# Side tasks of a selective-scan kernel set to new places among its 64 scan steps

## Chip, cores and metric

The kernel runs on one core of a Trainium2 chip. Its metric is the device time of one execution in microseconds (us), of which the median of several runs counts. In the tables and rows PE is TensorE, DVE is VectorE, ACT is ScalarE, POOL is GpSimd, and SP issues the DMAs.

## What is computed

The input is x of 2 batches, 1024 tokens and 128 features. Four residual blocks follow one another, each on the layer norm of the x before it; with the shapes left out the reference is

```python
x = x + attn_a(layernorm(x))     # selective scan (Mamba)
x = x + layernorm(x) @ sign(W).T # FFN with signs for weights
x = x + attn_b(layernorm(x))     # gated linear recurrence
x = x + layernorm(x) @ sign(W).T

def attn_a(x):
    x_in, res = split(x @ in_proj_w + in_proj_b)           # 256 channels each
    xc = silu(conv_b + causal_conv4(x_in, conv_w))
    d_raw, Bm, Cm = split(xc @ x_proj_w + x_proj_b, 3)     # 16 each
    delta = softplus(d_raw @ dt_proj_w + dt_proj_b)
    # for each channel and each of 16 states n, over time:
    h = exp(delta * A[n]) * h + (delta * xc) * Bm[n]
    y = sum_n h * Cm[n] + xc * D_skip
    return y * silu(res) @ out_proj_w + out_proj_b

def attn_b(x):
    xn = rms_norm(x) * split_scale
    K = sigmoid(xn @ W_K); u, gi, go = split(xn @ W_ugg, 3)
    s = linear_scan(decay=shift(K), u * sigmoid(gi) * (1 - K))
    return s * sigmoid(go) @ W_out
```

## The kernel before

The tokens are cut into four chunks of 512 (two per batch). For each chunk the scan over time is done for one state n after another, so there are 64 **steps** s = 16 * chunk + n. Channels lie on partitions in two halves of 128, and a step has two halves:

- ACT makes `dA`, the decay exponentials of both halves (L796), and `bxT`, the products of u and B with tokens on partitions (four instructions, L786; every sixteenth step POOL does it, L576).
- PE turns `bxT` into channel order in a PSUM bank `bx` (the "turn", L1101). Every step with n = 0 has no turn: POOL makes its products in SBUF (`bxd`, L567).
- DVE scans each half (`hst`, L1071), one instruction per half.
- POOL multiplies each half by C (`hC`, L586); the last steps but one, 61 and 63, are done by DVE (L1079).
- PE adds `hC` up over the 16 states in the banks `yT`, turned to tokens (L1281, called "red"), four steps behind the scan.

Buffers tie the engines: ACT may be four turned steps ahead of PE (`N_BXT = 4`) and six steps ahead of DVE's scans (`N_DA = 6`); PE's turns use three banks, so a turn waits for the scan three halves earlier; `hC` has four buffers, so POOL waits for red of four steps before; and DVE waits for `hC` of four steps before.

Everything else is a **side task** with a short name. Stage 1 prepares a chunk for its scan: `stats`, `xlnp`, `xlnT` (layer norm and turn), `xc0/xc1` and `res0/res1` (convolution with in_proj, and gate, 512-column matmuls on PE), `xh`, `rh` (their evictions by ACT, with a Tanh behind the second half), `xc`, `sres` (DVE), `proj`, `pj`, `dt`, `sp`, `exp`, `ln`, `c1`, `soft`, `delta` (softplus; `soft` is POOL's, `delta` is followed by u on DVE), `bT`, `uTp`, `uT` (u and B turned). Chunk 0 has two parts, so stage 1 has parts 0 and 1 (chunk 0) and 2 to 4 (chunks 1 to 3). Stage 2 does all that follows the scan of a chunk: `yev` (ACT reads the sums from `yT`), `yp`, `yg`, `op`, `x1` (out_proj, residual), `x1p`, `x1T`, `ffn1`, `x2`, `rstd2`, `xs`, `xsp`, `xsT` (norms and turn), the gates `gi`, `u`, `k`, `go` (PE) with their Tanh `tgi`, `tk`, `tgo` (ACT), `w`, `v`, `n`, `yb` (DVE), `wo`, `x3`, `x3p`, `x3T`, `ffn2`, `x4`. Its chunk 3 is cut into parts 3 and 4. A part's number stands behind a task here, as in "yev of part 1".

All five engines run their instructions in the order in which the code issues them. That order is made by one loop, which every engine goes through:

```python
def in_order(stage1, stage2, step):
    for g in range(BEGIN, END + 1):
        for p in range(len(PARTS)):
            stage2(p, stage2_at(p, g))
        for p in range(len(S1_PARTS)):
            stage1(p, stage1_at(p, g))
        step(g // 2, g % 2)
```

`S1[p]` and `S2[p]` give each task a place g in half steps, relative to the start of its chunk's scan (S1) or to its end (S2); negative places before g = 0 are the opening, and places past the last step the end. A task takes its place on all engines alike. PSUM banks for tasks are dealt out in turn in the order of places (`bank_plan`), so a bank's user waits for the reader of its user before.

Of the kernel before, what the change touches and what calls it, by code (L numbers as in the profile page):

```python
# [67 lines left out]
def turned_before(s):  # L68
# [11 lines left out]
    dict(xlnp=-231, stats=-207, xlnT=-175, res0=-167, rh0=-159, xh0=-152, xh1=-148, rstd=-130, xc1=-125,  # L80
         xc0=-116, proj=-98, dt0=-96, dt1=-96, bTp=-95, pj=-95, sp1=-95, xln=-90, xb=-74, sp0=-71, bT=-69,
         res1=-69, xc=-59, exp=-54, relu0=-54, relu1=-54, c1=-51, ln=-41, uTp0=-41, soft=-36, uTp1=-23, rh1=-21,
         delta=-17, uT0=-15, sres=-7, uT1=2),
    dict(xlnT=-169, xh0=-138, xh1=-126, xlnp=-118, xc0=-112, xc1=-110, rstd=-109, proj=-82, stats=-74, dt0=-73,
         res0=-71, xln=-70, dt1=-67, res1=-64, xc=-57, pj=-52, xb=-50, sp0=-42, relu0=-36, relu1=-34, sp1=-33,
         rh0=-31, c1=-28, exp=-25, ln=-22, rh1=-21, soft=-21, bTp=-15, uTp0=-13, delta=-12, uT0=-6, bT=-4,
         uTp1=-2, sres=0, uT1=2),
    dict(stats=-89, xlnp=-85, xln=-83, xc0=-80, rstd=-56, xlnT=-56, res0=-46, xb=-31, xc1=-29, res1=-28,
         xh0=-28, rh0=-27, xc=-27, proj=-25, xh1=-25, rh1=-24, sres=-24, pj=-23, dt0=-22, dt1=-22, bTp=-21,
         c1=-20, exp=-20, soft=-20, sp0=-20, sp1=-20, bT=-17, delta=-11, ln=-10, uTp0=-9, uTp1=-2, uT0=1,  # L90
         uT1=1),
    dict(xln=-86, xb=-60, xlnp=-53, res0=-32, xlnT=-32, xc0=-31, rh0=-29, xc1=-27, xh0=-23, res1=-22, xh1=-22,
         xc=-21, rstd=-20, proj=-18, rh1=-18, pj=-16, sres=-16, dt0=-14, dt1=-14, bTp=-13, soft=-13, c1=-12,
         exp=-12, sp0=-12, sp1=-12, bT=-11, ln=-11, delta=-9, uTp0=-5, uT0=-1, uTp1=-1, uT1=0, stats=6),
# [4 lines left out]
S2 = (
    dict(yg=8, yp=8, yev=10, op=14, rstd1=14, x1=14, x1p=15, ffn1=16, rstd2=17, x1T=17, x2=17, xsp=20, xs=21,  # L100
         gi0=24, gi1=24, k1=24, xsT=25, u0=26, w0=26, k0=27, tgi0=27, tgi1=27, u1=27, v1=27, w1=27, tk1=28,
         v0=28, go1=30, tk0=30, go0=31, n1=31, tgo1=31, base=32, tgo0=32, n0=34, yb0=35, yb1=36, wo=38, x3=40,
         rstd3=41, x3p=46, ffn2=47, x4=47, x3T=48),
    dict(yg=10, yp=10, yev=11, op=12, x1=14, rstd1=15, x1p=15, rstd2=17, x2=17, ffn1=18, x1T=18, gi1=29, k0=29,
         xsp=29, tgi1=30, tk0=30, xs=30, xsT=30, gi0=32, go1=33, go0=34, k1=34, tgi0=34, u0=34, w0=34, v0=35,
         tgo1=36, u1=36, n0=37, tk1=39, v1=39, w1=39, yb0=39, n1=41, tgo0=41, yb1=42, wo=44, x3=44, base=45,
         x3p=45, rstd3=46, ffn2=48, x3T=52, x4=53),
# [1204 lines left out]
```

## Time and profile before

| what | value |
| --- | --- |
| median of 3 runs (lowest, highest) | 325.87 us (325.55, 328.27) |
| the profiled execution, as timed | 329.51 us |
| its span, first to last instruction | 327.8 us |
| granted TensorE clock, mean | 0.938 |
| busy: PE, DVE, ACT, POOL | 271.0, 273.0, 269.7, 253.7 us |
| first scan starts, last scan ends | 36.91, 290.15 us |

The profiled execution took 3.64 us more than the median; a change is worked out within the span and then taken from the median. The span has three stretches: the opening up to the first scan, the 64 steps, and the end in which the last chunk's stage 2 is finished. Busy time counts instructions in flight, and neighbours overlap by some 0.1 us, so the start of the next instruction tells more than the end of the one before.

### The profile page before, as it was taken

Reading aid. Unit: us, or ns where it says so; the run is one execution under the profiler, and the core shown is the slowest. Engines: PE = TensorE matmul, PEld = TensorE weight load, DVE = VectorE, ACT = ScalarE, POOL = GpSimd, SP = SyncE. Lnnn points to the kernel's source line nnn. Section 1 sums busy time; section 2 is a strip of 40 time slices with the busy share of each in tenths; the row PEclk is TensorE's granted clock in tenths of the full one; section 3 lists DMA queues with packets and bytes.
Section 4 is the critical chain, followed back from the end, with each engine's and each line's share of the span. In section 5 each row is a group of like instructions: output and inputs, shape, how many; then the busy total and the mean of one; then the engine's idle time right before and its main releaser. Section 6 shows DMA issues by size and latency. Waiting matters only on the chain. (4 is left out here: it accounts for less than half of the span.)

```text
span 327.8 us, 5277 instructions
## 1 busy us (share of the span) xinstructions
PE 271.0 (83%) x1650; PEld 208.0 (63%) x1650; DVE 273.0 (83%) x433; ACT 269.7 (82%) x545; POOL 253.7 (77%) x231
## 2 busy tenths in 40 slices
...
PEclk9899879798799999589999998998997999999999
...
GB/s 217 131 4 184 112 0 0 131 0 155 112 32 130 126 3 58 113 0 115 15 9 121 128 5 145 23 0 130 31 98 126 5 58 136 2 0 0 3 2 64
DMA packets 9487, 22.32 MB, mean 68 GB/s; under 512 B 1322, under 2 KB 6420, under 8 KB 7412
## 3 DMA queue, kind: packets, MB, share of 16 engines
...
q8 instruction: 13, 0.21, 0.3%
...
## 5 line engine op out<-in xcount | busy, mean ns | idle before, releaser
L586 POOL TENSOR_TENSOR hC<-hst,crep 128x512 f32<-128x512 f32 x124 | 176.4, 1452 | 20.4 <-DVE hst L1071 13.2
L786 ACT ACTIVATE bxT<-uT,bT 128x256 f32<-128x256 f32 x224 | 95.0, 498 | 0.0
L1101 PE MATMUL bx<-ident,bxT 128*128 128x128 f32 x480 | 69.7, 289 | 24.7 <-ACT bxT L786 17.7
L796 ACT ACTIVATE dA<-delta,aneg 128x512 f32<-128x512 f32 x128 | 84.7, 713 | 0.0
L1101 PEld LDWEIGHTS bx<-ident,bxT 128*128 128x128 f32 x480 | 57.2, 148 | 41.8 <-ACT bxT L786 27.1
L1071 DVE TENSOR_TENSOR_SCAN hst<-dA,hst,bx 128x512 f32<-128x512 f32 x60 | 73.0, 1263 | 11.4 <-ACT dA L796 5.5
L1071 DVE TENSOR_TENSOR_SCAN hst<-dA,bx 128x512 f32<-128x512 f32 x60 | 69.3, 1201 | 14.2 <-PE bx L1101 10.1
L1281 PE MATMUL yT<-ident,hC 128*128 128x128 f32 x512 | 70.7, 285 | 1.2 <-ACT ysb L737 1.1
L1281 PEld LDWEIGHTS yT<-ident,hC 128*128 128x128 f32 x512 | 62.4, 148 | 6.5 <-issue 4.0
L1207 PE MATMUL side<-xT,wkg 128*128 128x512 f32 (+1 forms) x64 | 29.8, 578 | 3.6 <-ACT xT L719 1.8
L1146 PE MATMUL side<-xlnT,wtap 128*128 128x512 f32 (+1 forms) x64 | 26.9, 562 | 0.0
L475 POOL TENSOR_SCALAR ve<-mv 128x4 f32<-128x4 f32 (+1 forms) x19 | 4.3, 225 | 28.5 <-DVE mv L860 27.8
L478 POOL TENSOR_TENSOR rstd<-ve,powers 128x4 f32<-128x4 f32 (+2 forms) x19 | 20.3, 1066 | 1.6
L857 DVE BATCH_NORM_STATS2 st<-xt 128x6 f32<-128x128 f32 x64 | 14.2, 281 | 5.4 <-DMA xt<-in_L_attn_a_x_dram 4.9
L1146 PEld LDWEIGHTS side<-xlnT,wtap 128*128 128x128 f32 x64 | 12.7, 208 | 8.9 <-issue 8.1
L1207 PEld LDWEIGHTS side<-xT,wkg 128*128 128x128 f32 x64 | 11.1, 198 | 10.5 <-issue 7.3
L514 POOL TENSOR_TENSOR delta<-scc,delta 128x1024 f32<-128x1024 f32 (+1 forms) x4 | 8.8, 2197 | 10.3 <-DVE delta L909 10.3
L719 ACT ACTIVATE xT<-side 128x512 f32<-128x512 f32 (+1 forms) x10 | 5.5, 547 | 13.4 <-PE side L1101 13.4
L600 ACT ACT_TABLE_LOAD x9 | 11.5, 1283 | 2.0 <-PEq L1302 1.7
L1108 PE MATMUL side<-ident 128*128 128x128 f32 x78 | 10.9, 301 | 1.6 <-POOL ident L461 1.6
L1108 PEld LDWEIGHTS side<-ident 128*128 128x128 f32 x78 | 10.0, 157 | 2.2 <-POOL ident L461 1.6
L1114 PE MATMUL side<-opw,yg 128*128 128x128 f32 x56 | 8.2, 305 | 3.4 <-issue 3.4
...
## 6 DMA issues: line engine op xcount, KB each, us to landing
...
```

The source lines that it names most:

```text
L478: nc.gpsimd.tensor_tensor(rstd[i][:, 0:n, j0:j1], ve[i][:, 0:n, j0:j1], powers[:, 0:n, j0:j1], ALU.pow).then_inc(s_rstd[norm_place(i)], 1)
L586: nc.gpsimd.tensor_tensor(hC[:, s % N_HC, h], states(s)[:, h], crep[:, q % N_CREP, s % PER_CREP, :], ALU.mult).then_inc(hc_done, 1)
L600: act.preload_act_table_set(name)
L786: last = nc.scalar.activation(bxT[:, t % N_BXT, j, :], uT[:, par, j, :], ACT.Copy, scale=bT[:, par, j, n:n + 1])
L796: nc.scalar.activation(dA[:, s % N_DA, h, :], delta[:, par, h, :], ACT.Exp, scale=aneg[:, h, n:n + 1]).then_inc(dA_done, 1)
L857: nc.vector.bn_stats(st[i][:, j, :], src[:, j, :]).then_inc(s_bst[norm_place(i)], 1)
L1071: nc.vector.tensor_tensor_scan(out=states(s)[:, h, :], data0=dA[:, s % N_DA, h, :], data1=src, initial=0.0 if first else kept(s, h), op0=A ...
L1101: last = nc.tensor.transpose(bank[:, j * 128:(j + 1) * 128], src[:, j, :], ident[:, :])
L1108: nc.tensor.transpose(bank[:, 0:128], ident[:, :], ident[:, :])
L1146: last = nc.tensor.matmul(bank[:, 0:n], wtap[:, t, h * 128:(h + 1) * 128], xlnT[:, t0 + t:t1 + t], start=(t == 0), stop=(t == KC - 1))
L1207: nc.tensor.matmul(bank[:, 0:t1 - t0], wkg[:, lo:lo + 128], xT[:, t0:t1], start=True, stop=True).then_inc(ready[h], 1)
L1281: last = nc.tensor.matmul(yT[q][:, j * DI + h * 128:j * DI + (h + 1) * 128], hC[:, r % N_HC, h, t:t + 128], ident[:, :], is_transpose=True ...
```

## The change

The two tables get other places. Which instructions there are, and how many, stays the same; so do SP's order and every wait but one: `rh` of chunk 0 on ACT now waits for the bias `hrb` (`s_bias`), since its first half stands ahead of the task that covered it before. The places of the last tasks of each dictionary go with the rest. Two lines of the table and the new wait:

```diff
-    dict(xlnp=-231, stats=-207, xlnT=-175, res0=-167, rh0=-159, xh0=-152, xh1=-148, rstd=-130, xc1=-125,
...
+    dict(stats=-277, res0=-248, xlnp=-248, xlnT=-183, rh0=-148, xc1=-140, xh0=-136, xh1=-136, pj=-119, xln=-117,
...
                         if c:
                             act.wait_ge(s_sres, p)
                             act.wait_ge(s_delta, p)
+                        else:
+                            act.wait_ge(s_bias, 1)
                         half, tanh = gate_scratch(c)
```

ACT around the first `dA` (the last instruction of the opening that the first scan needs), before; `sca` is `xh`; `sres` and `yg` are `rh` and its Tanh; `scc` and `scd` are `exp` and `ln`:

```order
L662 ACTIVATE sres<-yT,hrb 128x256
L703 ACTIVATE scc<-scc 128x2x256
L629 ACTIVATE xlnT<-xlnT 128x3
L635 ACTIVATE xlnT<-side 128x512
L706 ACTIVATE scd<-scc 128x2x256
L619 ACTIVATE xln<-xt,rstd 128x128 x4
L662 ACTIVATE sres<-side,hrb 128x256
L600 ACT_TABLE_LOAD
L670 ACTIVATE yg<-sres 128x2x256
L662 ACTIVATE sres<-side,hrb 128x256
L670 ACTIVATE yg<-sres 128x2x256
L710 ACTIVATE uT<-yT 128x512
```

The next rows there are `bT`, the first `dA`, `uT`, `bxT` of step 1, `dA` of step 1 and only then `xh0` of part 2 (L645). The same place after the change:

```order
L708 ACTIVATE scd<-scc 128x2x256
L664 ACTIVATE sres<-side,hrb 128x256
L600 ACT_TABLE_LOAD
L672 ACTIVATE yg<-sres 128x2x256
L712 ACTIVATE uT<-side 128x512
L664 ACTIVATE sres<-side,hrb 128x256
L672 ACTIVATE yg<-sres 128x2x256
L645 ACTIVATE sca<-yT,hcb 128x512
L798 ACTIVATE dA<-delta,aneg 128x512 x2
L712 ACTIVATE uT<-yT 128x512
L645 ACTIVATE sca<-yT,hcb 128x512
L653 ACTIVATE scd<-sca 128x1024
```

`xh0` of part 2 has moved ahead of the first `dA`, and `xh1` with its Tanh ahead of `bxT` of step 1.

PE around step 31, before; L1146 are the convolution's matmuls `xc0` and `xc1` of part 4, L1281 red, `bx` turns, L1207 gates:

```order
L1207 MATMUL side<-xT,wkg 128x512
L1101 MATMUL bx<-ident,bxT 128x128 x8
L1207 MATMUL side<-xT,wkg 128x512
L1193 MATMUL side<-ident,u 128x128 x4
L1146 MATMUL side<-xlnT,wtap 128x512 x4
L1281 MATMUL yT<-ident,hC 128x128 x16
L1101 MATMUL bx<-ident,bxT 128x128 x8
L1281 MATMUL yT<-ident,hC 128x128 x8
L1146 MATMUL side<-xlnT,wtap 128x512 x4
L1101 MATMUL bx<-ident,bxT 128x128 x8
```

and after:

```order
L1209 MATMUL side<-xT,wkg 128x512 x3
L1195 MATMUL side<-ident,u 128x128 x4
L1103 MATMUL bx<-ident,bxT 128x128 x8
L1209 MATMUL side<-xT,wkg 128x512
L1148 MATMUL side<-xlnT,wtap 128x512 x8
L1283 MATMUL yT<-ident,hC 128x128 x16
L1103 MATMUL bx<-ident,bxT 128x128 x8
```

Both halves of the convolution of part 4 now stand together between the turn of step 31 and red of step 27.

ACT around `yev` of part 1 (`ysb`), after, where before it stood behind `bxT` of step 37, one step later:

```order
L645 ACTIVATE sca<-side,hcb 128x512
L798 ACTIVATE dA<-delta,aneg 128x512 x2
L645 ACTIVATE sca<-side,hcb 128x512
L653 ACTIVATE scd<-sca 128x1024
L788 ACTIVATE bxT<-uT,bT 128x256 x4
L739 ACTIVATE ysb<-yT 128x512 x2
L798 ACTIVATE dA<-delta,aneg 128x512 x2
```

Here `yev` follows `bxT` of step 36 and stands ahead of `dA` of step 36.

## Rows read from the trace of the kernel before

**Rows 1.** The page's part 2: clock granted to TensorE in 40 slices.

```profile
PEclk9899879798799999589999998998997999999999
```

**Rows 2.** Busy time by stretch: us, then PE, PEld, DVE, ACT, POOL, clock, DMA.

```profile
0.00:36.90 36.90, 31.08 (x142) 21.82 (x142) 21.95 (x72) 20.88 (x45) 12.04 (x28) 0.95 0.47 144
36.90:160.00 123.10, 100.44 (x586) 75.44 (x586) 99.33 (x101) 118.80 (x233) 111.98 (x83) 0.89 0.19 66
236.40:290.20 53.80, 43.84 (x314) 36.62 (x313) 53.31 (x80) 44.00 (x93) 49.01 (x45) 0.97 0.21 69
290.20:327.80 37.60, 29.92 (x199) 24.63 (x197) 29.87 (x95) 13.50 (x34) 10.76 (x21) 1.00 0.05 15
```

**Rows 3.** The same view, from `dA` of step 0 to that of step 49.

```profile
35.86:231.56 195.70, 163.08 (x982) 122.85 (x982) 165.09 (x188) 187.48 (x368) 177.01 (x136) 0.91 0.18 65
```

**Rows 4.** Timeline of ACT in the steps: start, us, what, idle before and releaser.

```profile
47.02 0.69 ACT L645 ACTIVATE sca<-side,hcb 128x512 f32<-128x512 f32 x1 [0.82 <-PE side L1146]
107.46 1.09 ACT L737 ACTIVATE ysb<-yT 128x512 f32<-128x512 f32 x2 [1.59 <-PE yT L1281]
130.72 0.69 ACT L697 ACTIVATE scc<-side,vec 128x512 f32<-128x512 f32 x1 [0.64 <-PE side L1184]
193.72 0.60 ACT L719 ACTIVATE xT<-side 128x512 f32<-128x512 f32 x1 [1.08 <-PE side L1101]
221.72 0.60 ACT L729 ACTIVATE tgi<-side 128x512 f32<-128x512 f32 x1 [0.86 <-PE side L1207]
223.32 0.60 ACT L729 ACTIVATE kb<-side 128x512 f32<-128x512 f32 x1 [1.00 <-PE side L1207]
```

**Rows 5.** Timeline of ACT in the opening: `pj`, `exp` of part 1, first `dA`.

```profile
24.65 0.47 ACT L677 ACTIVATE pj<-side,xpb 48x256 f32<-48x256 f32 x1 [0.56 <-PE side L1168]
28.50 0.63 ACT L703 ACTIVATE scc<-scc 128x512 f32<-128x512 f32 x1
32.39 1.28 ACT L600 ACT_TABLE_LOAD   x1
35.86 1.33 ACT L796 ACTIVATE dA<-delta,aneg 128x512 f32<-128x512 f32 x2
40.54 0.67 ACT L645 ACTIVATE sca<-yT,hcb 128x512 f32<-128x512 f32 x1
```

**Rows 6.** Timeline of DVE from u of part 0 to step 2.

```profile
30.22 1.65 DVE L932 TENSOR_TENSOR u<-delta,xc 128x512 f32<-128x512 f32 x1
34.17 0.69 DVE L932 TENSOR_TENSOR u<-delta,xc 128x512 f32<-128x512 f32 x1
36.91 2.33 DVE L1071 TENSOR_TENSOR_SCAN hst<-dA,bxd 128x512 f32<-128x512 f32 x2
48.38 1.22 DVE L1071 TENSOR_TENSOR_SCAN hst<-dA,bx 128x512 f32<-128x512 f32 x1 [5.37 <-PE bx L1101]
```

**Rows 7.** Timeline of DVE: `v1`, `v0` of part 0; delta of part 4; steps 47, 49.

```profile
154.67 2.79 DVE L1012 SCALAR_TENSOR_TENSOR tgi<-kb,tgi 128x512 f32<-128x512 f32 x1
...
158.57 0.66 DVE L1012 SCALAR_TENSOR_TENSOR tgi<-kb,tgi 128x512 f32<-128x512 f32 x1
...
217.47 2.29 DVE L926 TENSOR_TENSOR delta<-delta,scd 128x1024 f32<-128x1024 f32 x1 [2.46 <-POOL delta L520]
227.36 2.33 DVE L1071 TENSOR_TENSOR_SCAN hst<-dA,bx 128x512 f32<-128x512 f32 x2 [2.04 <-PE bx L1101]
235.19 1.28 DVE L1071 TENSOR_TENSOR_SCAN hst<-dA,hst,bx 128x512 f32<-128x512 f32 x1 [1.04 <-PE bx L1101]
```

**Rows 8.** Busy time by stretch, around steps 30 to 37 (columns as in rows 2).

```profile
152.10:174.20 22.10, 20.78 (x118) 14.24 (x117) 21.99 (x20) 21.95 (x46) 17.92 (x13) 1.00 0.24 87
155.11:180.22 25.11, 23.38 (x146) 17.08 (x143) 25.11 (x23) 25.00 (x53) 20.93 (x14) 1.00 0.15 55
```

**Rows 9.** The same view: `xc1` of part 2, and `xc0` of part 4.

```profile
41.20:47.00 5.80, 5.80 (x11) 2.48 (x10) 1.82 (x2) 5.00 (x12) 5.25 (x5) 0.62 0.00 0
162.20:166.00 3.80, 3.80 (x14) 1.83 (x12) 3.80 (x4) 3.80 (x9) 0.81 (x1) 1.00 0.00 0
```

**Rows 10.** Timeline of POOL: `hC` of step 31.

```profile
166.91 5.56 POOL L586 TENSOR_TENSOR hC<-hst,crep 128x512 f32<-128x512 f32 x3 [3.90 <-PE yT L1281]
```

**Rows 11.** Timeline of the end: DVE's two longest idle times, ACT's `xsT` of part 4.

```profile
303.27 0.61 DVE L978 SCALAR_TENSOR_TENSOR xt<-bx,rstd,xt 128x128 f32<-128x128 f32 x2 [1.61 <-PE bx L1120]
...
311.10 0.42 DVE L1003 SCALAR_TENSOR_TENSOR tgi<-tgi,bx 128x256 f32<-128x256 f32 x1 [1.96 <-ACT tgi L729]
...
313.43 0.38 ACT L719 ACTIVATE xT<-bx 128x256 f32<-128x256 f32 x1 [0.54 <-PE bx L1101]
```

**Rows 12.** Timeline of POOL: its last `hC` of the scan.

```profile
283.07 7.17 POOL L586 TENSOR_TENSOR hC<-hst,crep 128x512 f32<-128x512 f32 x5
```

**Rows 13.** Busy time from `hC` of step 36 to that of step 60 (columns as in rows 2).

```profile
182.84:285.29 102.45, 83.43 (x566) 66.82 (x566) 94.14 (x133) 93.20 (x189) 95.40 (x85) 0.95 0.21 71
```

More of the change, by code:

```diff
@@ L79 @@
 S1 = (
-    dict(xlnp=-231, stats=-207, xlnT=-175, res0=-167, rh0=-159, xh0=-152, xh1=-148, rstd=-130, xc1=-125,
[L81 to L94, printed above, removed]
@@ L95 @@
-    dict(xln=-49, xlnp=-47, xlnT=-44, res0=-42, rh0=-38, xc0=-33, xc1=-28, xc=-27, xh0=-27, res1=-25, xh1=-25,
-         proj=-22, rh1=-21, pj=-19, bTp=-18, bT=-15, sres=-15, stats=-15, dt1=-14, dt0=-12, soft=-10, c1=-9,
-         exp=-9, ln=-9, sp0=-9, sp1=-9, delta=-5, uTp0=-3, uTp1=-3, uT0=-1, uT1=1, xb=3, rstd=8),
+    dict(stats=-277, res0=-248, xlnp=-248, xlnT=-183, rh0=-148, xc1=-140, xh0=-136, xh1=-136, pj=-119, xln=-117,
+         sp0=-113, xc0=-111, sp1=-101, xc=-101, bT=-98, proj=-94, dt0=-93, dt1=-87, rstd=-85, bTp=-76, exp=-76,
+         ln=-62, relu0=-58, relu1=-57, c1=-50, res1=-46, soft=-46, uTp0=-26, delta=-16, rh1=-13, uT0=-11,
+         uT1=-11, xb=-9, uTp1=-7, sres=-6),
```

54 lines of the change are left out of this document (34 added, 20 removed).

## The prediction

> **What bounds the kernel now.** The table of stretches comes first [rows 2]. In the steps up to 160 us ACT is busy for 118.8 of 123.1 us, POOL for 112.0 and DVE for 99.3: ACT feeds the scans and sets the pace. From 236.4 to 290.2 us DVE is busy for 53.3 of 53.8 us and ACT for 44.0: there DVE's own queue is the bound. The handover is near step 49, whose scan starts at 235.19 [rows 7]; after it DVE has no idle time worth naming until the end of the kernel. So three things can move the time: when ACT brings the scans to step 49, how much of DVE's side work is done by then, and what idles in the end.
>
> For ACT, the stretch from its first `dA` (35.86) to that of step 49 (231.56) is 195.70 us long and busy for 187.48 [rows 3]: 8.2 us are idle. The timeline shows where: it waits for PE, in `xh1` of part 2 (0.82), `yev` of part 0 (1.59), `sp` of part 3 (0.64, and 0.45 just before), `x1T` of part 1 (1.08), the gates of part 1 (0.86, 1.00, and 0.42 for their `xsT`) [rows 4]. That is what a better order could give back on ACT, and no more. DVE's waits before the handover fall on the same places, and some are its own: 5.37 us at step 2 for a turn that stands behind a convolution on PE [rows 6], 2.46 for POOL's `soft`, 2.04 and 1.04 for turns at steps 47 and 49 [rows 7].
>
> **The change, stretch by stretch.** No instruction is added, so I walk the new order with the old durations, and write down every wait that I find.
>
> *Opening.* PE now does `res0` of part 1 ahead of `bTp` and `proj`, so `pj` of part 1 slips from 24.65 [rows 5] to about 25.25. Of the `dt` pair the second half stands first, and six warm-up transposes then lie between the two; ACT's `sp` waits some 0.8 us for them. `exp` of part 1 thus ends near 30.7 where it ended at 29.1 (28.50 plus 0.63). Behind it stand `xln`, `bT`, `ln`, `rh`, the table load of 1.28, two Tanhs, `uT`, `rh`, and now also `xh0` of part 2 (0.67) [rows 5]: the first `dA` starts at about 37.3 instead of 35.86. DVE waits for the first Tanh at 35.2, and has then `sres`, delta, u and its product with B, a copy and `sres` to do, 3.6 us: the first scan starts at 38.8, against 36.91 [rows 6]. I count +1.9 us here. In this u of part 0 took 1.65 us beside POOL's `soft` and that of part 1, of the same shape, 0.69 alone [rows 6]; I take the short one for both and for the product behind it, since POOL's `soft` now comes after them. The Trainium skill (SBUF — State Buffer, Who interferes with whom) says that a DVE instruction with two SBUF inputs and a GpSimd one that reads SBUF exclude each other; the row agrees. By a view in which the 1.65 belonged to the instruction itself, this sum would be 1.9 higher and the forecast 325.3. The new wait for the bias costs nothing: ACT stood idle there.
>
> *To step 30.* The convolution of part 2 now runs on PE before the first turn, so steps 2 and 3 don't stand behind it: DVE's 5.37 us and ACT's 0.82 go. `yev` of part 0 comes later against red of step 15, since `xc1` of part 3 has moved from ahead of it to steps earlier; ACT's 1.59 go. `sp` of part 3 stands behind `dA` and `bxT`, so its 0.64 and 0.45 go. I find no new wait of over 0.3 us. ACT's work from `dA` of step 0 to that of step 30 grows by 0.5 (gate Tanhs of part 0 that stood behind it). With 0.3 us idle in place of 4.3, `dA` of step 30 starts at 153.1; it was 155.11. But DVE then has four gate operations (`w`, `v`) still to do that stood before step 30, 4.6 us with their durations of before. At the same state of work it is 0.7 us ahead. So the opening's 1.9 us are repaid, and 0.7 more.
>
> *Steps 30 to 36.* All eight gate operations of part 0 now follow step 30. From `w0` to step 34 the trace holds 22.1 us of unbroken DVE work [rows 8], with both halves of step 29 in it (2.5), so the new row from step 30 to 34 takes 19.6: step 34 starts at 173.5 and its first half is done at 174.7. `yev` of part 1 stands one step earlier on ACT than before. From `dA` of step 30 to `yev` ACT took 25.1 us [rows 8]; without `tk0`, `base` and one step's pair, which stood in it, 19.4 remain, so ACT arrives at 172.5. But red of step 31 stands behind the turn of step 35, whose bank is free only when the first half of step 34 is scanned: 174.7, and 0.6 for the turn and 1.0 for red make 176.3. Here ACT waits 3.7 us, a wait that wasn't there, and what it had gained is gone: `dA` of step 36 starts at 177.2 (177.39 before, by the same view), DVE's step 36 at 182.4 with 0.8 us more work done (181.57 before). The gain stands at zero.
>
> PE's two convolutions of part 4 stand together behind the turn of step 31. At 3.6 us each [rows 9] they end at 165.6, red of step 27 at 166.5, and POOL's `hC` of step 31, which waits for it, starts when it did (166.91, after 3.90 idle [rows 10]). DVE's gate operations cover this: it comes to step 33 at 170.7, and the turn is made by 169. If that cover were short, DVE would wait for the turn, and POOL with it.
>
> *Steps 36 to 49.* The waits of 1.08, 0.42, 0.86 and 1.00 [rows 4] go: `xs` of part 1 has been pulled ahead of step 45, and gates and `tk` lie apart. New are 1.5 us for `xs`, as POOL's `rstd2` is now done only near 210.7, and 0.8 for the first gate. ACT's `dA` of step 49 starts where it did, near 231.5. DVE, which waited 2.46, 2.04 and 1.04 here [rows 7], waits for the turn of step 44 (3.0, behind `xsp`) and for `dA` of steps 45 and 46 (2.6) instead; no turn stands behind a gate that waits for ACT. I get step 49 at 234.3, 0.9 earlier, with `v0` and `w1` of part 1 (1.8 us by their rows' length in this stretch) done. Together −2.7 us.
>
> *To the last scan.* DVE is full, and moves among its own tasks change nothing. One arrival is close: `tgo1` of part 1 comes to DVE at 255.0 and is wanted at 255.05. −2.7 stays.
>
> *End.* `w1` and `w0` of part 2 now follow the last scan, and u for `w0` comes from PE only after red of step 60: DVE waits 0.6. `x3` of part 2 fills the 1.61 us that DVE stood idle, and part 4's `xs` no longer waits behind it, so its `xsT` comes at 312.85, 0.6 before the row's 313.43 [rows 11]. PE's nine gates behind it then stand in an order in which DVE's last `yb` takes 8.2 us from there, against 7.5 before (another 1.96 idle goes, but in the middle). Net +0.6 and −0.4: the end starts 2.7 us early and is 0.2 longer.
>
> Sum: −0.7 to step 30, +0.7 to step 36, −2.7 to step 49, +0.2 in the end, so −2.5 us of the span's 327.77. The traced execution was timed at 329.51, 3.64 above the median; taken from the median, 325.87 − 2.5 gives **323.4**.
>
> **Rivals.** First, *a larger gain*: the 3.7 us wait of ACT at `yev` need not come. It rests on DVE's slow gate row, in which `v1` took 2.79 us beside POOL while its equal `v0` took 0.66 [rows 7]. In the new order POOL stands idle for red of step 27 (some 4 us [rows 10]) just when DVE does `v` and `n` of part 0. Then these run short, DVE is up to 3.1 us earlier at step 34, and the gain is kept: 320.3. The rule on SBUF above speaks for this one: it takes the length from the neighbour and not from the instruction. Against it stands that POOL has three `hC` to do before it stops.
>
> Second, *no change*: POOL is the bound behind the scenes. It is busy for 49.0 of the 53.8 us of the last stretch [rows 2], and its last `hC` ends at 290.24 (283.07 plus 7.17 [rows 12]), a tenth of a us after DVE's last scan. Delta and gate operations are moved but not fewer, so it pays the same contention; if its idle time from step 36 to step 60 (102.45 us less 95.40 busy, 7.1 [rows 13]) grows by the 2 us that it gains before, red of step 62 comes when it did: 325.9.
>
> Third, *slower*: PE's double convolution at step 31 runs at the lower clock. In the trace `xc1` of part 2 took 5.75 us, with a granted clock of 0.62 over 41.2 to 47.0, against 3.60 at 1.00 [rows 9]; the page shows dips to 5 or 7 tenths in five slices of 40 [rows 1]. Two at that pace last 11.5 us instead of 7.2: red of step 27 ends 4.3 us late, POOL's `hC` of step 31 with it, and DVE waits at step 33 for a turn at 173. POOL, which had 4 us idle there already, cannot win it back: 325.9 + 4.3 − 1 for waits that it fills, 329.2. It decides from the point at which the pair takes over 9 us. For it speaks that PE waited for gates before; against it that the granted clock was 1.00 in all of 152.1 to 180.2, with PE busy for 23.4 us of the last 25.1 [rows 8], and the work there is the same.
>
> **How the numbers follow.** Chances: 0.41 for the forecast (321.5 to 325), 0.23 for the larger gain (316.5 to 321.5), 0.16 for no change (325 to 328), 0.20 for slower (328 to 333). The walk counts the waits that I looked for, and misses some, which is why the side above is given over a third. The range is 317 to 329.5: it leaves out the lowest tenth of the large gains and about two thirds of the slow cases, some 0.16. About 1% (3.3 us) can be told from no change. Faster by more than that, below 322.6, holds the large gain and a third of the forecast's width: 0.36. Slower, above 329.1, is three quarters of the slow cases: 0.15. The rest, 0.49, is within 1%.
>
> **What would show it.** In the changed kernel's profile the first scan should start at 38.8 (right within 0.7), no idle DVE should stand at step 2, `yev` of part 0 should not wait, and `dA` of step 30 should start near 153. At `yev` of part 1 ACT should wait for 2 to 5 us; with under 1 us the first rival is right. POOL's `hC` of step 31 should start near 167; over 170, with a granted clock below 0.8 at 158 to 170, is the third. Step 49 should start near 234.3, the last scan end near 286. If POOL's last `hC` ends over 2 us after DVE's last multiplication, it is the second. Wrong altogether would be the forecast if DVE stood idle after step 49 by more than 2 us.

## The result, and the profile after

The changed kernel takes 325.88 us (median of 22 executions, 322.25 to 328.22), the kernel before 327.04 in as many beside it. The medians are 1.2 us apart, the means (325.40 and 327.59) 2.2. The ratio is 0.9932, 95% interval 0.9906 to 0.9958; it is taken over the executions within 1.5% of each kernel's quickest, to which the traces of `e_mix` and `e_quiet` further down don't belong, so that only lengths of stretches and single waits are read from those two. In us the ratio means some 2.2 less, where 2.5 less were forecast. The time forecast, 323.4, did not come: it was counted from the first median, 325.87 in three executions, which lies 1.2 below that of 22. 325.88 lies in the band that the prediction gave to no change (325 to 328).

The two traces differ by more, 327.8 and 321.0 us of span, and the first thing to read is why. Executions of one kernel differ by 6 us, and the later runs give each kernel further traces: `b_again` and `b_third` are the kernel before, `a_again` is the changed one. Here each is cut at the first scan and at the scan of step 22 (columns as in [rows 2]). The trace of before that the prediction used, an execution of 329.51 us:

```profile
0.00:36.90 36.90, 31.08 (x142) 21.82 (x142) 21.95 (x72) 20.88 (x45) 12.04 (x28) 0.95 0.47 144
36.90:117.90 81.00, 65.06 (x387) 49.72 (x388) 63.94 (x55) 77.99 (x154) 72.57 (x49) 0.89 0.19 70
117.90:325.50 207.60, 174.87 (x1123) 136.46 (x1122) 187.03 (x308) 170.79 (x348) 169.05 (x155) 0.95 0.16 54
```

The third trace of before, an execution of 325.60 us:

```profile
0.00:35.50 35.50, 30.94 (x142) 21.73 (x142) 21.93 (x72) 20.86 (x45) 11.88 (x28) 1.00 0.46 150
35.50:114.70 79.20, 63.00 (x387) 48.67 (x388) 64.90 (x55) 77.97 (x154) 72.28 (x49) 0.94 0.19 71
114.70:321.60 206.90, 173.70 (x1123) 135.12 (x1121) 188.22 (x308) 170.82 (x348) 169.39 (x155) 0.96 0.16 54
```

The changed kernel, an execution of 322.76 us:

```profile
0.00:38.50 38.50, 34.10 (x150) 23.20 (x151) 20.69 (x72) 22.27 (x47) 11.18 (x28) 1.00 0.46 138
38.50:117.90 79.40, 62.82 (x390) 47.75 (x389) 63.65 (x64) 78.95 (x156) 71.07 (x50) 0.91 0.20 71
117.90:318.90 201.00, 170.33 (x1114) 134.51 (x1112) 179.96 (x298) 168.56 (x344) 164.06 (x154) 0.97 0.16 55
```

And its second trace, an execution of 325.60 us, near its median:

```profile
0.00:39.90 39.90, 35.30 (x150) 24.00 (x151) 21.33 (x72) 22.24 (x47) 10.86 (x28) 0.96 0.41 133
39.90:120.80 80.90, 64.34 (x390) 49.07 (x389) 64.10 (x64) 78.99 (x156) 71.11 (x50) 0.89 0.18 70
120.80:321.60 200.80, 169.94 (x1114) 135.21 (x1112) 179.69 (x298) 168.36 (x344) 163.97 (x154) 0.97 0.15 55
```

The last stretch hardly differs between executions of a kernel: 206.9 to 207.6 before, 200.8 to 201.0 after. What differs lies ahead of step 22. So the fair pair is `b_third` (granted clock 0.958 in the mean) and the changed kernel's first (0.957), both with 1.00 up to the first scan. (`b_again` has 1.00 there, too, but was held up at step 16, as shown below.) Between them, by the exact starts of the scans, the change costs 3.0 us by the first scan and 0.2 up to step 22, and gives back 6.1 behind it: −2.8, close to the 2.2 of the means. The pair of the prediction's trace and the changed kernel's first would overstate it by 4 us: the former came 1.4 us later to its first scan, with a clock of 0.95 for 1.00, took 1.8 longer up to step 22, with 0.89 for 0.94, and 0.7 longer behind it.

The rows of the changed kernel that answer to those of before follow. Its clock by slices, to [rows 1]:

```profile
PEclk9999977959999999979999999979797999999999
```

From `dA` of step 0 to that of step 49, to [rows 3]:

```profile
37.07:228.15 191.08, 157.13 (x977) 118.15 (x976) 160.39 (x193) 187.52 (x369) 170.30 (x135) 0.95 0.19 67
```

ACT's idle time there is 3.6 us against 8.2, with the same work (187.5). `b_third` has 192.67 us for the same stretch, busy for 187.44, so 5.2 idle (`b_again` 9.0): of the waits in [rows 4] some belonged to the execution. DVE at the first scan (`sres`, step 0), at the gate row of part 0 (`v0`, `v1`; step 32, first half; `n0`, `n1`; step 32, second half; `yb1` and a copy), and at step 49, to [rows 6, 7]:

```profile
34.40 1.39 DVE L896 SCALAR_TENSOR_TENSOR sres<-yg,sres 128x512 f32<-128x512 f32 x1 [1.86 <-ACT yg L672]
...
38.56 2.33 DVE L1073 TENSOR_TENSOR_SCAN hst<-dA,bxd 128x512 f32<-128x512 f32 x2
...
159.47 1.27 DVE L1014 SCALAR_TENSOR_TENSOR tgi<-kb,tgi 128x512 f32<-128x512 f32 x2
160.66 1.22 DVE L1073 TENSOR_TENSOR_SCAN hst<-dA,bxd 128x512 f32<-128x512 f32 x1
161.79 2.32 DVE L1023 TENSOR_TENSOR_SCAN tgi<-kb,tgi 128x512 f32<-128x512 f32 x2
164.02 1.20 DVE L1073 TENSOR_TENSOR_SCAN hst<-dA,bxd 128x512 f32<-128x512 f32 x1
165.14 0.67 DVE L1029 SCALAR_TENSOR_TENSOR tgo<-tgo,tgi 128x512 f32<-128x512 f32 x1
165.72 0.17 DVE L1036 COPY scar<-tgi 128x2 f32<-128x2 f32 x1
...
229.09 2.45 DVE L1073 TENSOR_TENSOR_SCAN hst<-dA,hst,bx 128x512 f32<-128x512 f32 x2 [0.65 <-PE bx L1103]
```

POOL at `hC` of step 31, to [rows 10], and ACT at `yev` of part 1:

```profile
166.35 4.21 POOL L586 TENSOR_TENSOR hC<-hst,crep 128x512 f32<-128x512 f32 x3 [6.93 <-PE yT L1283]
```

```profile
173.29 1.09 ACT L739 ACTIVATE ysb<-yT 128x512 f32<-128x512 f32 x2 [0.71 <-PE yT L1283]
```

The reader is to see that POOL stands idle from 159.4 to 166.35, and that everything DVE does in just that time is short: `v0` and `v1` take 1.27 us together, where `v1` alone took 2.79 [rows 7]. And ACT waits 0.71 us at `yev`, not the 3.7 of the prediction. The end runs from the last multiplication of DVE (284.40) to 318.81, 34.4 us; before it was 34.1 in both traces.

### The profile page after: what moved, and what is told of

Same layout as the page of the kernel before. It is cut to its first block, busy times and chain, and to the rows that moved or that the text cites. A ratio compares the mean times of both kernels' runs of the same rounds, so it can differ in the third digit from the quotient of the medians.

```text
span 321.0 us, 5281 instructions
## 1 busy us (share of the span) xinstructions
PE 267.2 (83%) x1650; PEld 205.5 (64%) x1650; DVE 264.3 (82%) x433; ACT 269.8 (84%) x545; POOL 246.3 (77%) x231
## 4 chain that ended last, share of the span: by engine, by line
ACT 27%; PE 22%; issue 7%; DVE 6%; POOLq 0%; DVEq 0%; ACTq 0%; POOL 0%
ACT bxT L788 10%; ACT dA L798 9%; PE side L1209 6%; PE bx L1103 4%; PE yT L1283 4%; DVE hst L1073 2%; PE side L1116 2%; PE side L1148 2%; ACT xs L752 1%; PE side L1110 1%; DVE tgi L1023 1%; ACT scc L699 1%; ACT sca L700 1%; DVE st L859 1%; ACT scc L705 1%
## 5 line engine op out<-in xcount | busy, mean ns | idle before, releaser
L586 POOL TENSOR_TENSOR hC<-hst,crep 128x512 f32<-128x512 f32 x124 | 170.3, 1408 | 19.5 <-PE yT L1283 11.4
L1103 PE MATMUL bx<-ident,bxT 128*128 128x128 f32 x480 | 71.7, 292 | 32.4 <-ACT bxT L788 23.9
L1209 PE MATMUL side<-xT,wkg 128*128 128x512 f32 (+1 forms) x62 | 27.5, 550 | 0.9 <-ACT xT L721 0.5
L1148 PE MATMUL side<-xlnT,wtap 128*128 128x512 f32 (+1 forms) x56 | 20.5, 506 | 0.0
L1148 PEld LDWEIGHTS side<-xlnT,wtap 128*128 128x128 f32 x56 | 10.2, 189 | 6.4 <-issue 5.4
L1209 PEld LDWEIGHTS side<-xT,wkg 128*128 128x128 f32 x62 | 10.4, 195 | 5.5 <-issue 4.4
L1148 PE MATMUL yT<-xlnT,wtap 128*128 128x512 f32 (+1 forms) x24 | 9.4, 528 | 0.8 <-issue 0.8
```

The source lines that it names most:

```text
L586: nc.gpsimd.tensor_tensor(hC[:, s % N_HC, h], states(s)[:, h], crep[:, q % N_CREP, s % PER_CREP, :], ALU.mult).then_inc(hc_done, 1)
L1103: last = nc.tensor.transpose(bank[:, j * 128:(j + 1) * 128], src[:, j, :], ident[:, :])
L1148: last = nc.tensor.matmul(bank[:, 0:n], wtap[:, t, h * 128:(h + 1) * 128], xlnT[:, t0 + t:t1 + t], start=(t == 0), stop=(t == KC - 1))
L1209: nc.tensor.matmul(bank[:, 0:t1 - t0], wkg[:, lo:lo + 128], xT[:, t0:t1], start=True, stop=True).then_inc(ready[h], 1)
```

## The experiments

Ratios are to the kernel before.

**The opening alone** (`e_open`), against the kernel before:

```diff
-    dict(xlnp=-231, stats=-207, xlnT=-175, res0=-167, rh0=-159, xh0=-152, xh1=-148, rstd=-130, xc1=-125,
...
+    dict(stats=-277, res0=-248, xlnp=-248, xlnT=-183, rh0=-148, xc1=-140, xh0=-136, xh1=-136, pj=-119, xln=-117,
...
-         c1=-20, exp=-20, soft=-20, sp0=-20, sp1=-20, bT=-17, delta=-11, ln=-10, uTp0=-9, uTp1=-2, uT0=1,
...
+         c1=-18, exp=-18, soft=-18, sp1=-18, delta=-14, ln=-14, bTp=-13, uTp0=-11, bT=-6, uT0=-6, uTp1=-1,
```

> The kernel before with the new places of parts 0 to 2 of stage 1 (chunks 0 and 1) and the new wait; uTp1 and uT1 of part 2 stay near their old places. Theory: the opening is a cost. The first scan starts 1.5 to 2 us later than in the kernel before (near 38.5), the 5.37 us of idle DVE at step 2 go, and ACT, which sets the pace, is still 1 to 2 us behind at its dA of step 16 (before 92.10). As nothing later is changed, the time is 1 to 2 us above the kernel before: ratio 1.002 to 1.007. Rival: the opening is where the gain comes from, since the idle DVE at step 2 is gone and the idle ACT there too; then dA of step 16 stands at 91.5 or earlier and the ratio is 0.993 to 0.997.

Measured: 1.0142 (1.0091 to 1.0193), 4.7 us slower, over twice what was expected. Its trace, of its quickest execution:

```profile
38.40:118.30 79.90, 61.69 (x380) 48.48 (x379) 63.58 (x55) 76.88 (x152) 71.23 (x49) 0.89 0.19 71
118.30:325.90 207.60, 173.59 (x1123) 134.68 (x1122) 186.63 (x308) 170.79 (x348) 169.04 (x155) 0.96 0.15 54
```

Step 22 comes at 118.35, 3.6 us behind `b_third`, and the rest is as long as before (207.6). The opening is a loss of its own; the idle DVE at step 2 is gone, and that does not repay it.

**The old opening with all the rest new** (`e_rest`; parts 0 to 2 of S1 from before in the changed kernel):

```diff
-    dict(stats=-277, res0=-248, xlnp=-248, xlnT=-183, rh0=-148, xc1=-140, xh0=-136, xh1=-136, pj=-119, xln=-117,
...
+    dict(xlnp=-231, stats=-207, xlnT=-175, res0=-167, rh0=-159, xh0=-152, xh1=-148, rstd=-130, xc1=-125,
...
```

> The changed kernel with the old places of parts 0 to 2 of stage 1; all places from chunk 2 on and all of stage 2 are the new ones. Theory: the opening is a cost, so without it the kernel gains what the new opening loses: 1 to 2 us below the changed kernel, ratio to the kernel before 0.986 to 0.990, its first scan near 36.9 with the idle DVE at step 2 back, dA of step 16 near 92. Rival: the gain comes from the opening; then this kernel is at 0.998 to 1.003.

1.0467 (1.0413 to 1.0520), far from both. PE's timeline at `xc1` of part 3:

```profile
111.87 2.07 PE L1148 MATMUL side<-xlnT,wtap 128*128 128x512 f32 x2 [9.77 <-ACT sca L645]
```

It waited 9.77 us for a bank that `xh0` of part 3 had to read first: by the table, `uTp1` of part 2 now stood between `xc0` and `xc1` of part 3 and turned the deal of the three banks by one. The trial told nothing of the opening.

**The same with the bank order mended** (`e_old_open`), with `bTp`, `bT`, `uTp` and `uT` of part 2 at the new places:

```diff
-         xh0=-28, rh0=-27, xc=-27, proj=-25, xh1=-25, rh1=-24, sres=-24, pj=-23, dt0=-22, dt1=-22, bTp=-21,
-         c1=-20, exp=-20, soft=-20, sp0=-20, sp1=-20, bT=-17, delta=-11, ln=-10, uTp0=-9, uTp1=-2, uT0=1,
-         uT1=1),
+         xh0=-28, rh0=-27, xc=-27, proj=-25, xh1=-25, rh1=-24, sres=-24, pj=-23, dt0=-22, dt1=-22, c1=-20,
+         exp=-20, soft=-20, sp0=-20, sp1=-20, bTp=-13, delta=-11, uTp0=-11, ln=-10, uTp1=-9, bT=-6, uT0=-6,
+         uT1=-5),
```

> The changed kernel with the old places of parts 0 to 2 of stage 1, but bTp, bT, uTp and uT of part 2 at the new ones, so that PE has the order of the changed kernel from step 13 on and no bank is waited for. Theory: the parts of the change add up. The opening alone cost 4.5 us (1.0142), so without it the changed kernel's 0.993 becomes 0.977 to 0.984, with steps 17 to 63 as long as in the changed kernel and no idle PE of 9.77 us. Rival: the middle's gain hangs on what the new opening has done by step 16; then the ratio is 0.990 to 1.000.

And **one move on top of it** (`e_old_xc1`), in part 2:

```diff
-    dict(stats=-89, xlnp=-85, xln=-83, xc0=-80, rstd=-56, xlnT=-56, res0=-46, xb=-31, xc1=-29, res1=-28,
+    dict(stats=-89, xlnp=-85, xln=-83, xc0=-80, rstd=-56, xlnT=-56, res0=-46, xb=-31, xc1=-31, res1=-28,
```

> The same with one move from the new opening: xc1 of part 2 on PE ahead of the turn of step 1 instead of behind it; nothing else moves on any engine. Theory: the idle DVE at step 2 is worth nothing, since ACT sets the pace there; step 2 gets its turn 3 us earlier, the turn of step 1 comes 0.5 to 1 us later, and the time is that of the kernel with the old opening within 0.7 us. Rival, as the prediction had it: the idle at step 2 and ACT's wait for xc1 are a loss, and the time is 1 to 3 us lower.

Measured: 1.0040 (1.0007 to 1.0074) and 1.0041 (1.0004 to 1.0077). Both are above the 0.990 to 1.000 of the rival, and far from the theory's 0.977 to 0.984: the parts don't add up. Yet behind step 22 `e_old_open` takes the 200.8 us of the changed kernel, with 84.4 between the first scan and step 22, where `b_third` has 79.2:

```profile
41.10:125.50 84.40, 65.57 (x401) 50.24 (x400) 62.65 (x64) 80.45 (x158) 69.22 (x50) 0.92 0.19 67
125.50:326.30 200.80, 170.18 (x1114) 134.81 (x1112) 179.98 (x298) 168.32 (x344) 163.91 (x154) 0.97 0.15 55
```

Some of the late first scan is that execution's (clock 0.88 up to it); in `e_old_xc1` it starts at 38.68 (0.96), and to step 22 it is 84.4 again. What is lost is lost early, and PE's timeline in `e_old_xc1` shows two places (convolution of part 2; `uTp0` of part 2 ahead of red of step 6), with ACT's `xln` of part 3 that holds up the first:

```profile
31.32 5.37 PE L1148 MATMUL yT<-xlnT,wtap 128*128 128x512 f32 x8 [3.87 <-issue]
...
83.06 1.09 PE L1195 MATMUL side<-ident,u 128*128 128x128 f32 x4 [3.52 <-DVE u L934]
```

```profile
27.55 1.65 ACT L619 ACTIVATE xln<-xt,rstd 128x128 f32<-128x128 f32 x4 [1.35 <-PE side L1103]
```

`xln` of part 3 has its new place (−99) in the opening, too. In the old order it falls ahead of `sp1` of part 1 and waits for PE to have read the `xln` before; `xlnT` of part 2 comes 2.7 us late, PE is idle 3.87 us, the convolution behind it takes 5.37 us (granted clock 0.79 over 30 to 38) where `b_third` has 3.67, and `uT`, which stands ahead of the first `dA` on ACT, comes late with it: `dA` starts at 37.73 instead of 34.49. So this was not the old opening. The move of `xc1` alone was worth nothing, as expected.

**The turn of u back** (`e_mix`), against `e_old_open`:

```diff
-         exp=-20, soft=-20, sp0=-20, sp1=-20, bTp=-13, delta=-11, uTp0=-11, ln=-10, uTp1=-9, bT=-6, uT0=-6,
-         uT1=-5),
...
+         c1=-20, exp=-20, soft=-20, sp0=-20, sp1=-20, bT=-17, delta=-11, ln=-10, uTp0=-9, uTp1=-7, uT0=-4,
+         uT1=-3),
```

> The old places of parts 0 to 2 of stage 1 and the new ones for all else, as in the kernel with the old opening, but with bTp, bT and uTp0 of part 2 at their old places too, and uTp1, uT0 and uT1 of part 2 at -7, -4 and -3: u then is not turned straight behind its delta, so that PE need not wait 3.5 us for it ahead of red of step 6. Theory: what the old opening lost there (POOL's idle 5.45 at step 10 and all that followed) is gone; step 22 starts within 1.5 us of where it starts in the kernel before (117.5 to 119.5), and from there to the end it takes DVE 200 to 202.5 us, as with all new places of the later parts, against 207.6: ratio 0.975 to 0.986, below the changed kernel. Rival: the loss by step 22 comes from chunk 2's preparation among the first steps and not from the turn of u; then step 22 is at 122 or later and the ratio 0.995 to 1.005.

Measured: 0.9994 (0.9954 to 1.0034). Behind step 22 it is 200.8 us once more, but step 22 stands at 126.1: PE was idle for the same 3.87 us ahead of the convolution, which took 6.32. PE's wait for u was down to 1.08 us, so the turn of u is not what was lost. The time is the rival's; of how late step 22 is, 7.5 us stand already at the first scan (43.03, `b_third` 35.53), with a clock of 0.84 up to it. The old opening with chunk 2's `xln` at its old place, too, was not tried.

**The convolution of part 2 late again** (`e_late_xc`), against the changed kernel:

```diff
-    dict(stats=-145, xln=-107, xlnT=-91, xlnp=-77, xc0=-67, rstd=-40, xc1=-39, res1=-33, xh0=-32, res0=-30,
-         xb=-30, xh1=-30, rh0=-28, xc=-28, rh1=-25, sres=-25, proj=-24, dt0=-22, dt1=-22, pj=-22, sp0=-20,
+    dict(stats=-145, xln=-107, xlnT=-91, xlnp=-77, rstd=-40, res1=-33, xc0=-31, xb=-30, xc1=-29, xh0=-28,
+         res0=-28, rh0=-28, xc=-28, xh1=-25, rh1=-25, sres=-25, proj=-24, dt0=-22, dt1=-22, pj=-22, sp0=-20,
```

> The changed kernel with the convolution of part 2 (xc0, xc1), res0 and the evictions xh0, xh1 back at about their old places, behind the first dA on ACT and around the turn of step 1 on PE; chunk 0 keeps its new places. It splits the cost of the opening. Theory: it lies in what stands ahead of the first dA, xh0 of part 2 and uTp1 of part 1 behind xc1; then the first dA comes 0.6 us or more earlier, the ratio to the kernel before is 0.980 to 0.988. Rival: it lies in the order of chunk 0 (res0 ahead of proj, dt1 ahead of dt0, exp and soft later); then this kernel stays at 0.990 to 0.997.

Measured: 1.0215 (1.0168 to 1.0261), neither. PE now waits for u with nothing to do, and the convolution follows late, its first half at a granted clock of 0.87:

```profile
38.68 1.09 PE L1195 MATMUL side<-ident,u 128*128 128x128 f32 x4 [6.19 <-DVE u L934]
39.56 1.91 PE L1161 MATMUL yT<-xlnT,win 128*128 128x512 f32 x2
41.27 4.11 PE L1148 MATMUL side<-xlnT,wtap 128*128 128x512 f32 x8
```

Over 30 to 40 us PE is busy for 3.46 and its granted clock is 0.50; the changed kernel, with the convolution there, has 9.45 and 1.00. ACT waits 2.05 us for it and 4.48 for `res0` behind it, and DVE, which has `xc` of part 2 ahead of the scan of step 2, is idle for 9.17; that scan starts at 58.57, for 46.86 in the changed kernel. In the new opening the early convolution is thus a gain; what is left to cost something is chunk 0's order, which wasn't tried by itself.

**POOL's idle time filled** (`e_fill`):

```diff
+                    if (s, half) == (30, 1):
+                        pool.wait_ge(s_wkg, 1)
+                        for i in range(3):
+                            if i:
+                                pool.wait_ge(s_spare, i)
+                            nc.gpsimd.tensor_tensor(spare[:, :], wkg[:, 0:CT], wkg[:, CT:2 * CT], ALU.mult).then_inc(s_spare, 1)
```

> The changed kernel with three more multiplications of 128x512 on POOL behind hC of step 30, of two constant tiles into a spare one that nobody reads: they fill POOL's idle 6.93 us, in which DVE does v and n of part 0. Theory of the neighbour: v0, v1, n0 and n1, which took 0.67, 0.69, 1.20 and 1.20 beside an idle POOL, take 2 us or more longer in sum, step 34 starts 2 to 3 us later, ACT waits 2.5 to 4 us at yev of part 1 instead of 0.71, and dA of step 36 is 2 to 3 us later: ratio to the kernel before 0.998 to 1.003 where the changed kernel has 0.993. Rival, the lengths belong to the instructions: the four stay at 3.8 us in sum, the wait at 0.7 and the ratio at 0.993.

Measured: 1.0112 (1.0060 to 1.0165), 1.8% above the changed kernel: more than expected, and in the direction of the neighbour. POOL (`spare`, then `hC` of step 31), DVE (`v0`, `v1`; step 32; `n0`, `n1`; step 32; `yb1` and the copy) and ACT (`yev` of part 1):

```profile
162.09 4.65 POOL L594 TENSOR_TENSOR spare<-wkg 128x512 f32<-128x512 f32 x3
169.17 4.09 POOL L587 TENSOR_TENSOR hC<-hst,crep 128x512 f32<-128x512 f32 x2 [2.44 <-PE yT L1290]
```

```profile
162.29 3.31 DVE L1021 SCALAR_TENSOR_TENSOR tgi<-kb,tgi 128x512 f32<-128x512 f32 x2
165.53 2.29 DVE L1080 TENSOR_TENSOR_SCAN hst<-dA,bxd 128x512 f32<-128x512 f32 x1
167.74 2.31 DVE L1030 TENSOR_TENSOR_SCAN tgi<-kb,tgi 128x512 f32<-128x512 f32 x2
169.97 2.23 DVE L1080 TENSOR_TENSOR_SCAN hst<-dA,bxd 128x512 f32<-128x512 f32 x1
172.12 1.69 DVE L1036 SCALAR_TENSOR_TENSOR tgo<-tgo,tgi 128x512 f32<-128x512 f32 x1
173.73 1.23 DVE L1043 COPY scar<-tgi 128x2 f32<-128x2 f32 x1
```

```profile
182.25 1.08 ACT L746 ACTIVATE ysb<-yT 128x512 f32<-128x512 f32 x2 [6.89 <-PE yT L1290]
```

`v0` and `v1` take 3.31 us for 1.27, step 32 takes 4.52 for 2.42, `yb1` 1.69 for 0.67, even a copy of two columns 1.23 for 0.17. ACT's wait grows from 0.71 to 6.89, and from step 22 to the end it takes 208.5 us instead of 201.0:

```profile
120.70:329.20 208.50, 171.53 (x1113) 136.10 (x1111) 188.16 (x298) 168.36 (x344) 169.30 (x157) 0.96 0.15 53
```

Three multiplications on an engine that was idle give the whole gain of the later parts back. It is not that they make POOL late: `hC` of step 31 starts 48.45 us after the scan of step 22, and 48.38 in the changed kernel, as it waits for PE either way. ACT, too, comes to `yev` 54.6 us after it in both. What comes later is DVE, by 4.6 us at step 34.

**Half of PE's pair undone** (`e_pair`):

```diff
-    dict(stats=-114, xln=-79, xlnp=-43, xlnT=-42, res0=-38, rh0=-36, xc0=-33, xc1=-33, xc=-27, xh0=-25,
+    dict(stats=-114, xln=-79, xlnp=-43, xlnT=-42, res0=-38, rh0=-36, xc0=-33, xc1=-28, xc=-27, xh0=-25,
```

> The changed kernel with xc1 of part 4 five half steps later, behind red of step 28, as the kernel before had it: only PE's order moves. POOL's idle time ahead of hC of step 31 then ends some 3.6 us earlier, near 163. Theory of the neighbour: n0 and n1 of part 0 now run beside hC of step 31 and take 0.5 to 2 us longer in sum, what POOL gains DVE loses, and xc1 stands ahead of the turn of step 34: ratio 0.993 to 0.997. Rival: the idle POOL was a loss; with hC of step 31 3 us earlier DVE doesn't wait 1.67 us at step 33, and the ratio is 0.988 to 0.991.

Measured: 0.9975 (0.9943 to 1.0006), some 1.4 us above the changed kernel, though the intervals overlap. POOL's idle time ends at 166.12 after 3.60 us, much as in the kernel before [rows 10]; `v` and `n` are still short (only the end of `n1` is beside `hC`), and what follows is beside `hC` and long (step 32's second half, `yb1` and its copy):

```profile
167.23 2.24 DVE L1073 TENSOR_TENSOR_SCAN hst<-dA,bxd 128x512 f32<-128x512 f32 x1
169.39 1.69 DVE L1029 SCALAR_TENSOR_TENSOR tgo<-tgo,tgi 128x512 f32<-128x512 f32 x1
171.01 1.25 DVE L1036 COPY scar<-tgi 128x2 f32<-128x2 f32 x1
```

In the changed kernel these are 1.20, 0.67 and 0.17. ACT waits 2.15 at `yev`, and the last stretch is 202.3 us. So an earlier `hC` shows no gain: what POOL wins DVE loses.

**POOL kept short in the kernel before** (`e_quiet`):

```diff
-                    nc.gpsimd.tensor_tensor(hC[:, s % N_HC, h], states(s)[:, h], crep[:, q % N_CREP, s % PER_CREP, :],
-                                            ALU.mult).then_inc(hc_done, 1)
+                    w = CT // 4 if 22 <= s <= 48 else CT
+                    nc.gpsimd.tensor_tensor(hC[:, s % N_HC, h, 0:w], states(s)[:, h, 0:w],
+                                            crep[:, q % N_CREP, s % PER_CREP, 0:w], ALU.mult).then_inc(hc_done, 1)
```

> The kernel before with POOL's hC in steps 22 to 48 on the first 128 of 512 columns; the other columns keep what stood there, so the sums over the states are left incomplete in these steps. No order changes, but POOL is busy for about a quarter as long there and DVE is beside it less. Theory: the gain of the later parts, 6.8 us from step 22 to the end, is mostly DVE's time beside POOL. Then sres of part 3, v1, n0 and yb1 of part 0 and delta of part 4 (2.19, 2.79, 2.23, 1.24 and 2.29) fall to their short lengths (1.20, 0.68, 1.19, 0.16 and 1.46), the stretch falls from 207.6 to between 199 and 204, and the ratio is 0.975 to 0.988. Rival: ACT's waits set the pace up to step 49 and DVE's long instructions are covered by them; then the stretch stays at 205.5 or more and the ratio at 0.993 to 1.000.

Measured: 0.9941 (0.9908 to 0.9974). DVE's long instructions all became short (`v1` 0.69, `yb1`'s copy 0.42), DVE was busy 9.8 us less from step 22 on (177.2 for 187.0), and that stretch took 206.9 us: next to nothing gained there. The stretch, and DVE's longest idle times in it, ahead of the turns of steps 47 and 49:

```profile
118.10:325.00 206.90, 175.98 (x1124) 138.34 (x1122) 177.19 (x308) 170.80 (x348) 122.55 (x155) 0.95 0.15 54
```

```profile
226.26 2.33 DVE L1072 TENSOR_TENSOR_SCAN hst<-dA,bx 128x512 f32<-128x512 f32 x2 [5.94 <-PE bx L1102]
...
234.09 1.28 DVE L1072 TENSOR_TENSOR_SCAN hst<-dA,hst,bx 128x512 f32<-128x512 f32 x1 [2.41 <-PE bx L1102]
```

The rival holds for the stretch: in the old order ACT and PE's turns set the pace and cover DVE's long instructions. (Where the ratio's 0.6% is from, the one trace doesn't show.) With `e_fill` this says that the gain needs both, the new order and a short DVE row: each alone leaves the last stretch at 206.9 to 208.5 us. (The row of `e_fill` is longer than that of the kernel before: `v`, `n`, step 32, `yb1` and the copy take 13.1 us for 11.3 in `b_third`. So some of its loss is its own.) Which of the moves behind step 32 the order's share hangs on was not tried.

**The kernels again** (`b_again`, `b_third`, `a_again`), with no edit.

> The kernel before, traced once more, for a second execution of it. Theory: the trace that the prediction was worked from had low granted clocks of its own in the opening (0.90 and 0.93 in the first 20 us, 0.62 at 41 to 47), which lengthened the wait at step 2. In an execution in which the clock is full there, DVE is idle for 2.5 to 4 us at step 2 instead of 5.37, and from the first dA to that of step 16 it takes 53.5 to 55 us instead of 56.24. Rival: the wait is one of the order, and 5.37 and 56.24 come back within 0.5.

> The kernel before, traced a third time. Its two traces so far were executions of 329.5 and 329.05 us, its median is near 327.3 and its quickest 325.2. In both, step 22 starts at 117.5 to 118 and DVE needs 207.6 us from there to the end. Theory: what differs lies ahead of step 22: where the scan of step 16 isn't held up beside POOL (6.08 us for 1.26 in the second trace, 2.22 in the first), step 22 comes at 113.5 to 116.5, the later stretch is 207.6 again, and the time is 325 to 328. Rival: the later stretch is the one that differs, and step 22 stands at 117.5 or later.

> The changed kernel, traced once more. Theory: from step 22 to the end it takes 200 to 202 us again, and what differs between executions is what lies ahead of step 22: with a lower granted clock at 30 to 40 us the first dA is at 38.5 to 40 instead of 37.07 and step 22 at 119.5 to 122 instead of 117.97. Rival: the executions differ in the later stretch.

`b_again` (329.05 us): step 2 idle for 3.94 us, as the theory had it, and 55.20 from the first `dA` to that of step 16, just past its 55. But the lead was lost right there. DVE's scan of step 16, first half, and POOL beside it:

```profile
91.24 6.08 DVE L1071 TENSOR_TENSOR_SCAN hst<-dA,hst,bxd 128x512 f32<-128x512 f32 x1
```

```profile
88.81 7.43 POOL L586 TENSOR_TENSOR hC<-hst,crep 128x512 f32<-128x512 f32 x6
97.40 3.40 POOL L586 TENSOR_TENSOR hC<-hst,crep 128x512 f32<-128x512 f32 x2 [1.16 <-DVE hst L1071]
```

The scan took 6.08 us: four multiplications of POOL ran beside it at their usual 1.28 us each, and it ended only when POOL had run out of work and waited for this very scan. In `b_third`, level up to there, it took 2.39:

```profile
91.00 2.39 DVE L1071 TENSOR_TENSOR_SCAN hst<-dA,hst,bxd 128x512 f32<-128x512 f32 x1
```

With the second half (1.25 after the long one, 2.23 after the short) they differ by 2.7 us, and step 22 by 2.75 (117.47 and 114.72). In both traces of the changed kernel POOL stops about when the scan of step 16 starts (idle for 2.85 and 3.33 us, for PE), and each half takes 1.26: 2.4 us together, for 3.5 to 7.3 in the three traces of before. So the changed kernel has a second such gap, which the prediction did not see; what it is worth was not tried. `a_again` is as expected, but for the place of the low clock (0.85 over 10 to 20 us): first `dA` 38.49, step 22 at 120.87, 200.8 to the end.

## Why the prediction was right, and where it was not

Against `b_third`, by the prediction's steps: the sum came out (−2.8 at a like clock, −2.2 in the means, for −2.5), the opening was under-counted, and two steps failed. That these errors cancel is luck. From the first `dA` to that of step 30, `b_third` and the changed kernel (columns as in [rows 2]):

```profile
34.49:152.41 117.92, 95.33 (x564) 71.29 (x564) 96.66 (x99) 114.94 (x227) 107.19 (x81) 0.91 0.18 66
37.07:152.75 115.68, 91.91 (x573) 69.71 (x573) 92.77 (x99) 114.83 (x227) 103.25 (x81) 0.93 0.19 67
```

- *Opening, +1.9.* It was +3.0 (35.53 to 38.56). `sp`'s wait is 0.73 as said, `xh0` stands ahead of the first `dA` as said. Under-counted is what precedes: `exp` of part 1 ends 2.1 us later than in `b_third` (29.87 and 27.75) and not 1.6, and `sres` took 1.39 beside POOL. (DVE's 1.77 for the DMA of `brep` cost nothing, as it then waits 1.86 for ACT's Tanh.) u of part 0 took 0.69 and not 1.65, with POOL idle. Here the Trainium skill (SBUF — State Buffer, Who interferes with whom) and the rows agree. The same section says that the order of issue and not the shape decides who blocks. That the shape doesn't is so here: one scan took 6.08 us in `b_again` and 2.39 in `b_third`. On the order of issue the measurement goes another way, and it decides: in `b_again` the scan started at 91.24, just ahead of a multiplication of POOL at 91.27, and still waited for that one and three more.
- *Gain to step 30.* **Failed.** `dA` of step 30 was forecast for 153.1 and came at 152.75, but `b_third` has it at 152.41 with nothing changed, so the fit is luck. From its first `dA` to that one ACT won 2.2 us, for 3.5 forecast, and the opening had cost it 2.6, for 1.4. The waits to be won were shorter in `b_third`: 3.0 us in all, where the trace used had 4.3 and `b_again` 5.2. `yev` of part 0 waited 1.59 in the first trace, 3.46 in `b_again`, 0.75 in `b_third`, and `xh1`'s 0.82 came with the 0.62 clock [rows 9]. In the changed kernel `yev` doesn't wait in the first trace, as said, but 1.46 in `a_again`.
- *`yev` of part 1, a wait of 3.7.* **Failed**: 0.71. The walk took DVE's gate row at the durations of [rows 8]. The first rival had named the mechanism, POOL idle for red of step 27 just then, and `e_fill` shows it: filled, the wait is there and larger (6.89). The rival's time (320.3) did not come: it took the failed gain to step 30 for granted. And the short row no longer covers PE's pair: DVE waits 1.67 us for the turn at step 33, as the prediction had said for that case.
- *Level at step 36.* Its scan starts at 178.84 and 178.92: level.
- *Steps 36 to 49.* Forecast 0.9 on the clock and 1.8 in work done; the scan of step 49 comes 1.7 earlier (230.78 and 229.09), and DVE's last multiplication ends 3.1 earlier (287.49 and 284.40) for 2.7. Two new waits are where they were put: 3.55 for the turn of step 44 (3.0), 0.74 for the first gate (0.8). ACT's 1.5 for `xs` and DVE's 2.6 for `dA` of steps 45 and 46 didn't come; 0.64 for `pj` of part 4 did, unforeseen.
- *End, +0.2.* 34.1 to 34.4.
- *No change by POOL*, *slower by PE's pair*: POOL's last `hC` ends before DVE's last multiplication (283.3 and 284.4). The granted clock was 1.00 over 156 to 168, and POOL's `hC` of step 31 started at 166.35, forecast 167. By these signs neither rival was at work, though the median lies in the band of no change.
